# Query features ahead of the next sample's statistics, absolute sums two per sample, an earlier bias shift and a regrouped last product in a two-phase transformer kernel

### What is the reference?

```python
def linear_attention(x, qkv_w, qkv_b, out_w, out_b):
    q, k, v = split_heads(x @ qkv_w + qkv_b)          # 16 heads of 16
    qf, kf = elu(q) + 1.0, elu(k) + 1.0
    kv = einsum('bhnd,bhne->bhde', kf, v)             # state of one sample
    z = sum(kf, axis=tokens)
    y = einsum('bhnd,bhde->bhne', qf, kv) / maximum(einsum('bhnd,bhd->bhn', qf, z), ATTN_EPS)
    return y @ out_w + out_b

def attention_and_mlp(src):
    x = src + linear_attention(layer_norm(src, g1, be1), qkv_w, qkv_b, out_w, out_b)
    h = gelu(layer_norm(x, g2, be2) @ w1 + b1)
    return x + h @ w2 + b2

def ternary_net(x):                                   # W -> clip(round(W / (mean|W| + 1e-5)), -1, 1)
    h = relu(x @ quantize(W1).T + b1)
    return h @ quantize(W2).T + b2

x = layernorm(src + attention_and_mlp(src))
out = layernorm(x + ternary_net(x))
```

### Which lines change?

It does six things. In steps 2 to 14 of the first phase VectorE makes the k/v state and the second half of the query features before the statistics of the last token tile of the sample ahead and the first level of its moments (before, these stood in front of both). ScalarE's sixteen absolute sums of the ternary weights, four at a time at the heads of four steps before, are made two at a time in steps 4 to 11, behind the query exponentials, and the thresholds are made once, in step 12. The first half of the MLP's bias shift goes behind the state of sample 0 and into another bank. The statistics of sample 1 and their moments go into step 0. Sample 0 of the MLP is normalised in two halves within the last `kv_part`. The last product takes six of its eight high blocks for all four tiles first, and then the rest tile by tile.

```diff
@@ scalar engine @@
...
-            act.wait_ge(s_f1, 16)
-            abs_sums(0, f1_raw, 0)
-            attention_step(1)
...
-            attention_step(3)
-            abs_sums(0, f1_raw, 1)
-            attention_step(4)
             act.wait_ge(s_f2, 16)
-            abs_sums(1, f2_raw, 0)
-            for i in range(FIRST, LAST):
+            for i in range(LIMITS - 8, LIMITS):
+                attention_step(i, lambda: abs_sums(2 * (i - LIMITS + 8)))
+            for i in range(LIMITS, S - 1):
                 attention_step(i)
-            abs_sums(1, f2_raw, 1)
...
             act.wait_ge(s_x, 16)
-            normalise(LN_X, 0, x_in, x1)
-            kv_part(S - 1)
+            kv_part(S - 1, lambda: normalise(LN_X, 0, x_in, x1, (0, 1)), lambda: normalise(LN_X, 0, x_in, x1, (2, 3)))
...
@@ vector engine, attention_step @@
...
-                if by_pool:
-                    stats(LN_SRC, j, src_sb[:, slot], (2,))
+                if late:
+                    stats(n, j, ahead_rows, (2,))
                 elif ahead:
...
                 q_features(i, 0)
-                if by_pool:
-                    stats(LN_SRC, j, src_sb[:, slot], (3,))
-                    dve.wait_ge(moments_done[LN_SRC], 2 * j)
-                    moments_level(0, dve, n, j)
+                if late:
+                    kv_state(i)
                 elif ahead:
                     moments_level(1, dve, n, j)
-                if by_pool:
-                    kv_state(i)
                 q_features(i, 1)
-                if ahead and not by_pool:
+                if late:
+                    stats(n, j, ahead_rows, (3,))
+                    if n == LN_SRC:
+                        dve.wait_ge(moments_done[LN_SRC], 2 * j)
+                        moments_level(0, dve, n, j)
+                    else:
+                        aggregate(n, j)
+                elif ahead:
                     moments_level(2, dve, n, j)
...
-            attention_step(0, more_biases, v_bias)
-            attention_step(1, lambda: scale_w1(0), lambda: scale_w1(1), shift_b1)
-            for i in range(2, FIRST):
+            attention_step(0, lambda: aggregate(LN_SRC, 1), None, v_bias, lambda: src_stats(1, 1), more_biases)
+            shift_b1(0)
+            attention_step(1, lambda: scale_w1(0), lambda: scale_w1(1), lambda: shift_b1(1))
+            for i in range(2, LIMITS):
                 attention_step(i)
...
@@ tensor engine @@
...
-            attention_step(0, before_state=lambda: shift_w1(0))
+            attention_step(0, behind_state=lambda: shift_w1(0))
             pe.wait_ge(wsplit, 2 * C + 2)
+            pe.wait_ge(b1c_done, 1)
             attention_step(1, before_state=lambda: shift_w1(1))
...
@@ last_ffn_down @@
...
-                for m in range(M):
+                for m in range(M - 2):
                     pe.wait_ge(*last_high(m))
-                    for t in (0, 1):
+                    for t in range(T):
                         product(last_bank(t), t, 0, m)
                 for t in range(T):
-                    for a in range(0 if t > 1 else 1, 2):
-                        for m in range(M):
-                            if t == 0:
-                                pe.wait_ge(ul_done, M * (S - 1) + m + 1)
-                            mm = product(last_bank(t), t, a, m)
+                    for m in range(M - 2, M):
+                        if t == 0:
+                            pe.wait_ge(*last_high(m))
+                        product(last_bank(t), t, 0, m)
+                    for m in range(M):
+                        if t == 0:
+                            pe.wait_ge(ul_done, M * (S - 1) + m + 1)
+                        mm = product(last_bank(t), t, 1, m)
                     mm.then_inc(last_mm, 1)
```

More of the change, by code:

```diff
@@ L235, in build @@
         passes3 = [(0, 0), (0, 1), (1, 0)]
-        FIRST, LAST = 5, 11
+        LIMITS = 12
         SIDE = 300
@@ L487, in mlp_step @@
                     if not back:
-                        pool.wait_ge(kf_done, 2 * S)
+                        pool.wait_ge(kvz_done, 2 * C * S)
                     pool.wait_ge(s_res, 16 * (i + 2))
@@ L502, in mlp_step @@
                     add_bias(S - 2)
+                    add_bias(S - 1)
                 if ahead:
                     scale(pool, LN_X, i + 2)
-                if not back:
-                    add_bias(S - 1)
-                if ahead:
                     scale(pool, LN_R, i + 1)
@@ L585, in k_exp, with kv_part @@
                                      bias=minus1[:]).then_inc(ek_done, 1)
-            def kv_part(i):
+            def kv_part(i, aside0=None, aside1=None):
                 if exists(i, 1):
@@ L591, in kv_part @@
                 v_tile(i, 1)
+                if aside0:
+                    aside0()
                 k_exp(i, 0)
                 v_tile(i, 2)
+                if aside1:
+                    aside1()
                 v_tile(i, 3)
@@ L606, in q_part, with attention_step @@
                     nc.scalar.activation(eq[:, m], eq[:, m], ACT.Exp, scale=-1.0).then_inc(eq_done, 1)
-            def attention_step(i):
+            def attention_step(i, aside=None):
                 norm_src(i + 1)
@@ L613, in attention_step @@
                 q_part(i)
+                if aside:
+                    aside()
                 if exists(i, DIRECT - 1):
@@ L617, in attention_step, with abs_sums, high_w1, high_w2 @@
                     split(i + 1, xTp, xh_done, xT)
[L619 to L625, removed]
+            def abs_sums(first):
+                for k in (first, first + 1):
+                    raw = f1_raw if k < 8 else f2_raw
+                    if k:
+                        act.wait_ge(abs_done, k)
+                    nc.scalar.activation(below2[:, 0:D], raw[:].rearrange("p a b -> p (a b)")[:, k % 8 * D:(k % 8 + 1) * D],
+                                         ACT.Abs, accum_out=abs_sum[:, k // 8, k % 8:k % 8 + 1]).then_inc(abs_done, 1)
+            def high_w1():
+                act.wait_ge(w1_scaled, C)
+                nc.scalar.activation(w1s[0][:].rearrange("p a b -> p (a b)"), w_scaled[:], ACT.Copy).then_inc(w_hi, 1)
+            def high_w2():
+                act.wait_ge(s_w2, 16)
+                nc.scalar.activation(w2_hl[:, :, 0:D], w2_raw[:], ACT.Copy).then_inc(w_hi, 1)
             act.wait_ge(setup_act, 3)
@@ L644, in _ @@
             split(1, xTp, xh_done, xT)
+            attention_step(1)
+            attention_step(2, high_w1)
+            attention_step(3, high_w2)
             act.wait_ge(s_f1, 16)
-            abs_sums(0, f1_raw, 0)
-            attention_step(1)
[L649 to L653, removed]
-            attention_step(3)
-            abs_sums(0, f1_raw, 1)
-            attention_step(4)
-            act.wait_ge(s_f2, 16)
-            abs_sums(1, f2_raw, 0)
-            for i in range(FIRST, LAST):
-                attention_step(i)
-            abs_sums(1, f2_raw, 1)
-            for i in range(LAST, S - 1):
+            act.wait_ge(s_f2, 16)
+            for i in range(LIMITS - 8, LIMITS):
+                attention_step(i, lambda: abs_sums(2 * (i - LIMITS + 8)))
+            for i in range(LIMITS, S - 1):
                 attention_step(i)
             act.wait_ge(s_x, 16)
-            normalise(LN_X, 0, x_in, x1)
-            kv_part(S - 1)
+            kv_part(S - 1, lambda: normalise(LN_X, 0, x_in, x1, (0, 1)), lambda: normalise(LN_X, 0, x_in, x1, (2, 3)))
             split(S - 2, yTp, yh_done, yT)
@@ L865, in low_src, with attention_step @@
                                             in_order(xT[0][:, c].bitcast(F32)), ALU.subtract).then_inc(xl_done, 1)
-            def attention_step(i, spare1=None, spare2=None, spare3=None):
+            def attention_step(i, spare1=None, spare2=None, spare3=None, spare0=None, spare4=None):
                 slot = (i + 2) % RING
@@ L874, in attention_step @@
                 n, j = (LN_X, 0) if isinstance(i, int) and i == S - 2 else (LN_SRC, i + 2)
-                by_pool = ahead and exists(i, DIRECT - 1) and n == LN_SRC
+                late = ahead and exists(i, DIRECT - 1)
+                ahead_rows = x_in if n == LN_X else src_sb[:, slot]
                 k_tile(i, 0)
+                if spare0:
+                    spare0()
                 if exists(i, 1):
@@ L885, in attention_step @@
                 k_features(i, 0)
+                if spare4:
+                    spare4()
                 k_tile(i, 3)
@@ L888, in attention_step @@
                     spare2()
-                if by_pool:
-                    src_landed(dve, j, slot)
-                    stats(LN_SRC, j, src_sb[:, slot], (0, 1))
+                if late:
+                    if n == LN_X:
+                        dve.wait_ge(s_x, 16)
+                    else:
+                        src_landed(dve, j, slot)
+                    stats(n, j, ahead_rows, (0, 1))
                 k_features(i, 1)
@@ L894, in attention_step @@
```

(90 more changed lines are left out.)

### What does the profiler show before the change?

The page is one execution under the profiler, slowest core; times in us unless marked ns, Lnnn a source line. Parts: engine busy times, 40 slices in busy tenths (PEclk is TensorE's granted clock), DMA queues, the critical chain, the costliest instruction groups (busy, mean ns, idle before and its releaser), DMA issues.

```text
span 867.1 us, 16920 instructions
## 1 busy us (share of the span) xinstructions
PE 849.0 (98%) x5800; PEld 736.7 (85%) x5800; DVE 730.7 (84%) x1765; ACT 526.7 (61%) x933; POOL 280.8 (32%) x286
## 2 busy tenths in 40 slices
PE   6999999999999999999999999999999999999997
PEld 4888888888888788988889898898988889888896
DVE  6889999999888997887878879788887878878776
ACT  3777756676665647484574846657475574845724
POOL 1032443434242515224043340424314152240421
PEclk9999999999999999999999999999999999999999
DMA  9134343443511222315232242322324223152201
GB/s 316 62 123 159 110 170 123 147 147 110 185 55 43 74 73 74 122 48 169 73 97 97 73 150 79 110 97 73 128 75 136 91 78 121 48 169 73 73 25 50
DMA packets 45690, 91.56 MB, mean 106 GB/s; under 512 B 4944, under 2 KB 29392, under 8 KB 45648
## 3 DMA queue, kind: packets, MB, share of 16 engines
q1 hardware_dynamic: 45232, 90.20, 30.3%
q10 hardware_dynamic: 416, 0.80, 0.3%
HBM read 52.71 MB, written 38.27 MB: 105 GB/s over the span
## 4 chain that ended last, share of the span: by engine, by line
PE 82%; DVE 9%; DMA 5%; ACT 2%; issue 1%; SPq 1%; POOLq 0%; POOL 0%; ACTq 0%; DVEq 0%
PE pH L1286 29%; PE pO L1475 13%; PE pO L1433 13%; PE pH L1455 13%; PE pO L1438 7%; DMA w_raw<-xhat_blocks 2%; DMA xhat_blocks<-w_raw 2%; PE pO L1286 2%; PE pT L1276 1%; PE pH L1352 1%; PE pT L1352 1%; DVE fq L953 1%; DVE w_raw L254 1%; DMA qkv_raw<-qkv_w_dram 1%; DVE x_sb L792 1%
## 5 line engine op out<-in xcount | busy, mean ns | idle before, releaser
L304 POOL TENSOR_TENSOR rstd<-veps,half 128x4 f32<-128x4 f32 x62 | 75.1, 1212 | 414.1 <-DVE veps L297 412.4
L1433 PE MATMUL pO<-w_hl,hT_h 128*128 128x512 f32 x512 | 131.1, 392 | 0.0
L1059 DVE TENSOR_TENSOR hT_l<-pH,hT_h 128x512 fp32r<-128x512 f32 x128 | 86.8, 688 | 47.8 <-ACT hT_h L681 47.7
L676 ACT ACTIVATE pH<-pH,b1c 128x512 f32<-128x512 f32 x128 | 84.7, 662 | 55.0 <-PE pH L1286 48.1
L1433 PEld LDWEIGHTS pO<-w_hl,hT_h 128*128 128x128 f32 x512 | 92.1, 189 | 16.5
L726 ACT ACTIVATE u_sb<-pH,cols 128x512 f32<-128x512 f32 x128 | 87.0, 689 | 24.5 <-PE pH L1455 24.5
L1190 DVE TENSOR_TENSOR uT_l<-u_sb,uT_h 128x512 fp32r<-128x512 f32 x128 | 88.5, 692 | 5.9 <-ACT uT_h L730 1.7
L693 ACT ACTIVATE x1T_h<-x 128x512 fp32r<-128x512 f32 x28 | 16.1, 624 | 113.4 <-DMA x<-x_blocks 113.4
L1286 PE MATMUL pH<-x1T_h,w_h 128*128 128x512 f32 x256 | 79.4, 391 | 1.9 <-DVE hT_l L1059 1.7
L681 ACT ACTIVATE hT_h<-pH 128x512 fp32r<-128x512 f32 x128 | 77.1, 602 | 4.0
L1286 PE MATMUL pH<-x1T_l,w_h 128*128 128x512 f32 x256 | 79.0, 390 | 0.0
(11 more groups left out here) (167 smaller groups left out, 1831.1 us busy)
## 6 DMA issues: line engine op xcount, KB each, us to landing
x_blocks<-blocks SPq DMA_DIRECT2D x28, 512.0 KB, 2.6
src_sb<-src_dram SPq DMA_DIRECT2D x16, 512.0 KB, 3.3
x_dram<-x_sb SPq DMA_DIRECT2D x16, 512.0 KB, 2.6
x_in<-x_dram SPq DMA_DIRECT2D x16, 512.0 KB, 3.6
r_sb<-src_dram SPq DMA_DIRECT2D x16, 512.0 KB, 3.3
out_dram<-o_sb SPq DMA_DIRECT2D x15, 512.0 KB, 3.3
x<-x_blocks SPq DMA_DIRECT2D x56, 128.0 KB, 2.9
x_turned<-x_blocks SPq DMA_DIRECT2D x56, 128.0 KB, 3.0
```

What stands on the lines that cost most here:

```text
L304: nc.gpsimd.tensor_tensor(rstd[n][:], veps[n][:], half4[:], ALU.pow).then_inc(scale_done[n], 1)
L676: nc.scalar.activation(pH[:, m % 4], pH[:, m % 4], ACT.Gelu, bias=b1c[:, m:m + 1]).then_inc(g_done, 1)
L1059: nc.vector.tensor_tensor(hT[1][:, m], pH[:, m % 4], hT[0][:, m].bitcast(F32), ALU.subtract).then_inc(hl_done, 1)
L1433: return nc.tensor.matmul(pO[:, t % 2], hT[0][:, m, t * P:(t + 1) * P], w2_hl[:, m], start=m == 0, stop=m == M - 1)
```

### How long did it take before?

| what | value |
|---|---|
| time, median of 3 runs | 870.05 us (867.91 to 870.79) |
| the profiled execution | 868.91 us, span 867.1 us |
| TensorE busy | 849.0 us (98%) |
| VectorE busy | 730.7 us (84%) |
| ScalarE busy | 526.7 us (61%) |
| GpSimd busy | 280.8 us (32%) |
| TensorE waits for its first operand | 7.6 us |
| granted TensorE clock | 0.999 of full speed |

### What was predicted before the run?

The prediction took TensorE to bound the kernel, 849.0 of 867.1 us. From 870 us it added 14.4 us for twelve longer steps and took off 1.5 us for the rest: 883 us, range 874 to 889.

### What happened to the run time?

New time over old: 1.0215, so slower.

The changed kernel takes 888.33 us (median of 4 runs, 888.09 to 889.12) against 870.0 us of the kernel before on the same chip: ratio 1.0215, 95% interval 1.0200 to 1.0231. It is slower. The two profiled spans are 886.4 and 867.1 us, 19.3 us apart.

What follows compares the result with a forecast made beforehand.

Steps and rivals of the forecast that it cites:

- The features gain nothing: Attention steps: query features made before the level gain nothing, as TensorE is in the output projection meanwhile.
- The slack: Between level and v tile: level 1.9 us late, 0.43 us spare, so v 1.5 us and TensorE's third tile 1.2 late.
- its strongest rival: GpSimd does not really hold normalisation in most steps, 1.9 us vanish, starts and ends gain 3: 867 us; faster 0.08.
- The size of the step: Steps 3 to 14: each takes 15.05 + 1.2 = 16.25 us, twelve steps lose 14.4 us.
- the first late tile: TensorE's third k/v tile starts 1.2 us late; the path closes on itself, so each step keeps that loss.
- The rest: Outside the steps' loss: 1.5 us back from fewer last-product stalls, bias shift off the first state, spread absolute sums.
- the bias shift that moved off the first state: First phase's start: counted as part of the 1.5 us gain, with no size of its own.
- VectorE's chain for each output tile: Last product: fewer stalls waiting for blocks, a gain this chain limits; part of the 1.5 us back.

### Why was the prediction right, and where it was not?

**The outcome.** Forecast were a slower kernel and 883 us, range 874 to 889; measured were 888.3, at the upper edge. Two misses, in the steps (1.6 us) and in all the rest (4.8 us), went the same way and used up nearly all of the range above the forecast. The main cause of the measured outcome is the one named: VectorE's last statistics and first level of moments behind the state and the second query features. That order alone, put into the kernel before, gave 884.9 us against 868.1 (ratio 1.0198), and the changed kernel with the old order took 872.7 us instead of 888.3.

**The features gain nothing.** The argument was that TensorE is in the output projection while VectorE makes them. The traces agree: the numerators follow the projection without a gap in both kernels. With the features 0.7 us earlier they start 0.17 us earlier, and that only lengthens TensorE's later wait for k.

**The slack.** The level was put at about 1.9 us late, where the trace of the kernel before gives 226.87 - 225.07 = 1.80 (the second features end at 226.87, the level at 225.07); it is 1.79 us late (3.56 us after TensorE's start on the state, 1.77 before). Behind it stood, in the step that was read, a wait of ScalarE for GpSimd (0.38 us) and only 0.43 us between the end of the normalisation and the first v tile. With so little slack most of the delay had to reach TensorE: the v tile was expected 1.5 us late and the third k/v tile 1.2, and they begin 1.80 and 1.52 us late. The forecast named as its strongest rival that the normalisation is not held by GpSimd in most steps, so that the delay vanishes in slack. The first half of that was so, and the forecast had read only one step: of the twelve normalisations of the kernel before, five waited for GpSimd (0.38 to 1.40 us). But in the other seven the scale was ready only 0.3 to 1.1 us before ScalarE began, less than the delay, and in the changed kernel all twelve wait, 2.7 to 3.6 us each.

**The size of the step, missed.** The forecast was 16.25 us a step, 1.2 us more, and 14.4 us in twelve. Measured were 16.53 us a step and 16.0 us in twelve, 182.5 to 198.4. The error in the step itself was 0.28 us; part of it cancelled by luck, because the forecast took one step of 15.05 us for all twelve, and they averaged 15.20. What it left out: moved back, the level lands just where VectorE makes the low part of the next sample's input, and the two GpSimd operations that run beside it take 0.5 to 0.7 us instead of 0.20. GpSimd's way from the level to the start of the normalisation grew from 3.0 to 3.5 us. With VectorE's low part held back until GpSimd was done, the steps went from 16.53 to 16.16 us. The forecast also took the first late tile as the loss of every step. A path that closes on itself takes as long as its own pieces together: with the level moved only one place back instead of two (one run, 878.9 us), the steps took 15.31 us where the low part missed GpSimd's small operations and 15.98 us where it met two of them.

**The rest, wrong in sign.** The forecast gave 1.5 us back for the other parts. They cost 3.3: the start lost 6.6 us, and the last attention steps and the rest gained 2.0 and 1.3. The start was the term that failed: the forecast counted only the bias shift that moved off the first state, as a part of the gain, and put the new place of VectorE's work for sample 1 at nothing. VectorE's statistics of sample 1, its moments and the query biases now stand between the k tiles of step 0. In both kernels ScalarE normalises sample 1 ahead of the first k exponential; its scale now comes later, so that the normalisation starts at 20.78 us instead of 18.00 and the exponential at 21.78 instead of 18.99, the k features are late, and TensorE waits 3.67 us for them. Then its granted clock is 0.50 until 34 us: the sixteen matmuls of the bias shift and the eight transposes, with 1.84 and 1.09 us before, take 3.25 and 1.95 us. With VectorE's old start alone the changed kernel took 882.6 us, 5.8 us less by the medians and 4 us less by the ratios to the kernel before (1.0169 against 1.0215), which took 868.1 us beside the one and 870.0 beside the other; step 1 was reached 6.0 us earlier.

**The gains that were there.** With the order and VectorE's start both undone, the kernel with the remainder of the change took 865.8 us, ratio 0.9963 (0.9952 to 0.9975). The forecast that VectorE's chain for each output tile limits what the regrouped last product gives holds in the trace: TensorE's last tiles of ten products are done in 1.1 us each, but VectorE takes 1.5 us a tile, and from its first tile to the end the kernel takes 8.8 us, 9.0 before. Between the last transposes of y and the end 1.3 us are gained. There TensorE waited 1.7 us for the low part of a hidden tile of the MLP and 0.6 us for a block of the last product in the kernel before, and 0.2 us in all in the changed one. Which edit removed these waits was not measured; the changed kernel also moves some pieces of the ternary weights and GpSimd's first residual sums.

### What carries over to other kernels?

Before an operation is moved back behind another on one engine, follow who waits for it through all engines until the path comes back to TensorE, and add up the slack on the way: here it was 0.43 us for a delay of 1.8. Look at more than one step: here ScalarE waited for GpSimd in five steps of twelve, and yet all twelve got longer. Where the path closes on itself over a step and is longer than TensorE's work, the new step time is the sum of its pieces and not the old one plus the first delay. A piece that moves also meets other company: look at which instruction of the engine next door it will now run beside, and at the idle time that a longer first step makes for TensorE's clock.

### What did the runs show of the hardware?

A GpSimd operation on 128x4 elements takes 0.20 us by itself. In the changed kernel the ones that start beside VectorE's low part, a subtraction with both inputs in SBUF, take 0.52 to 0.71 us, and each ends just after that instruction does. With the level moved only one place back, for example, one took 0.66 us from 97.54 us, where the first of two VectorE instructions of 0.64 us each ran from 97.45. Beside VectorE's sum of PSUM and SBUF, at 249.68 us in the changed kernel, GpSimd's operation kept its 0.20 us. The Trainium skill, "SBUF — State Buffer", section "Who interferes with whom", says that a VectorE instruction with two SBUF inputs contends with a GpSimd instruction that reads SBUF, and that the later one to issue waits for the whole of the first. These rows agree with it.

It goes the other way too. In the kernel before, two VectorE operations on 128x8 elements take 1.41 us together while GpSimd adds 128x1024 elements, and 0.37 us elsewhere:

```profile
255.99 2.40 POOL L494 TENSOR_TENSOR r_sb<-r_sb,row_b 128x1024 f32<-128x1024 f32 x1
...
257.14 1.41 DVE L824 TENSOR_SCALAR kvz<-mask,pO 128x8 f32<-128x8 f32 x2
```

The new order alone, in the kernel before, kept this meeting and took 1.42 us there. The changed kernel lets the addition start only behind the two operations, and they take 0.37 us; ScalarE loads a table of 1.28 us beside them in all three kernels, so that this load is not the cause. What the meeting alone is worth was not measured.

TensorE's granted clock in the changed kernel was 1.00 up to a wait of 3.67 us, and 0.50 from 28 to 34 us, while TensorE was busy. The waits of 1.5 to 1.7 us in its later steps left it at 1.00. With VectorE's old start alone it was 0.50 from 218 to 220 us, behind a wait of 1.82 us. It was also 0.50 from 28 to 30 us in the profiled execution with the old order and VectorE's old start together, where TensorE had only waited 0.5 us for the state but had shortly before run the sixteen one-column matmuls of the bias shift. With VectorE's old start alone, which is the same program up to there, it was 1.00 in that stretch; why it fell in the one and not in the other stays open.
